# A graph network's relation stage on groups of 11 tiles, with its edge dots moved to layer 1

## The diff under test

The relation stage takes layer 3's groups: a group's 11 tiles go through in four steps of 3, 3, 3 and 2 tiles, and a tile that reaches over two blocks enters the sums of both (19 sum products in a group). Its four steps share two PSUM banks of two blocks each, and VectorE adds a pair's sums to X, which before went in by a product with the identity. The types of a group are gathered as one row for each group; TensorE spreads that row over 90 partitions by one bf16 product, and ScalarE makes the turned one-hot of it with Abs and Relu, in place of VectorE's compares and TensorE's transposes. The edge dots leave GpSimd and the degree stage: VectorE makes them in layer 1, in eight pieces at steps 4 to 7 and 12 to 15, from a ring of four buffers that SyncE fills. They are gathered for the groups in layer 3.

```diff
+ATTR = 4
+ATTR_LOADS = (0, 1, 2, 3, 8, 9, 10, 11)
+DOT_STEPS = (4, 5, 6, 7, 12, 13, 14, 15)
...
-                        for tile, tab in ((lanes_i[0], dst_tab), (lanes_w, w_tab), (lanes_i[1], src_tab),
-                                          (lanes_i[2], type_tab)):
+                        for tile, tab in ((lanes_i[0], dst_tab), (lanes_w, w_tab), (lanes_i[1], src_tab)):
...
-                        pool.wait_ge(s_vrel, 1)
-                        a3 = attr[:, :].rearrange("p (t f) -> p t f", f=C)
-                        for h in range(TP):
-                            pool.dma_start(attr[:, :], edge_attr.rearrange("(p t) f -> p (t f)", t=ET)
-                                           [:, h * TE * C:(h + 1) * TE * C]).then_inc(s_attr, 16)
-                            pool.wait_ge(s_attr, 16 * (h + 1))
-                            pool.tensor_tensor(a3, a3, v_rel[0:EP, C:2 * C].rearrange("p (a f) -> p a f", a=1)
-                                               .broadcast_to([EP, TE, C]), ALU.mult).then_inc(s_prod, 1)
-                            pool.wait_ge(s_prod, 4 * h + 1)
-                            for k, n in enumerate((C // 2, C // 4, C // 8)):
-                                pool.tensor_tensor(a3[:, :, 0:n], a3[:, :, 0:n], a3[:, :, n:2 * n], ALU.add
-                                                   ).then_inc(s_prod, 1)
-                                pool.wait_ge(s_prod, 4 * h + 2 + k)
-                            pool.tensor_tensor(te_e[:, h * TE:(h + 1) * TE], a3[:, :, 0], a3[:, :, 1], ALU.add
-                                               ).then_inc(s_dot, 1)
-                            pool.wait_ge(s_dot, h + 1)
-                        pool.dma_start(te_tab[0:E].rearrange("(p t) -> p t", t=ET), te_e[:, :]).then_inc(s_tes, 16)
-                        hold(pool, s_tes, 16)
-                        for q in range(NQ):
...
+                            if not narrow and b.static and b.n in ATTR_LOADS:
+                                k = ATTR_LOADS.index(b.n)
+                                if k >= ATTR:
+                                    sp.wait_ge(s_dot, k - ATTR + 1)
+                                start_in_parts(sp, attr[:, k % ATTR, :], edge_attr.rearrange("(p t) f -> p (t f)", t=ET)
+                                               [:, k * TE * C:(k + 1) * TE * C], s_attr[k % ATTR])
...
+                        def edge_dots(h):
+                            a3 = attr[:, h % ATTR, :].rearrange("p (t f) -> p t f", f=C)
+                            dve.wait_ge(s_attr[h % ATTR], PARTS * (h // ATTR + 1))
+                            dve.tensor_tensor(a3, a3, v_rel[0:EP, C:2 * C].rearrange("p (a f) -> p a f", a=1)
+                                              .broadcast_to([EP, TE, C]), ALU.mult).then_inc(s_prod, 1)
+                            dve.wait_ge(s_prod, h + 1)
+                            dve.tensor_reduce(te_e[:, h * TE:(h + 1) * TE], a3, AX.X, ALU.add).then_inc(s_dot, 1)
...
+                            if not narrow and t.static and t.n in DOT_STEPS:
+                                edge_dots(DOT_STEPS.index(t.n))
...
+                        if r.static and r.n == 4:
+                            pool.indirect_dma_start(
+                                out=lanes_d[:, :], out_offset=None, in_=te_tab.rearrange("(a e) -> a e", a=1),
+                                in_offset=bass.IndirectOffsetOnAxis(ap=begin_i[0:GROUPS, NQ:NQ + 1], axis=1)
+                                ).then_inc(s_gl, 16)
...
+            TQ = tuple((lo, min(lo + G, GT)) for lo in range(0, GT, G))
+            HELD = [[k for k, (lo, n) in enumerate(TILE_BLOCKS) if lo <= u < lo + n] for u in range(UNROLL)]
+            WIDEST = max(HOT_AT[hi] - HOT_AT[lo] for lo, hi in TQ)
...
+            def tiles_of(b):
+                lo, hi = TQ[b.slot]
+                return lo, hi, hi - lo
...
+                    def onehot(b):
+                        lo, hi, n = tiles_of(b)
+                        hold(act, s_sc, b.n + 1)
+                        if b.from_(4):
+                            hold(act, s_mm, b.n - 3)
+                        for g in range(n):
+                            first, count = TILE_BLOCKS[lo + g]
+                            at = HOT_AT[lo + g] - HOT_AT[lo]
+                            ins = act.activation(oh[:, b.slot, at:at + count * BP], nodes[:, first * BP:(first + count) * BP],
+                                                 ACT.Abs, scale=-1.0, bias=sc[:, b.slot, g, PLACE:PLACE + 1])
+                        ins.then_inc(s_far, 1)
+                        hold(act, s_far, b.n + 1)
+                        width = HOT_AT[hi] - HOT_AT[lo]
+                        act.activation(oh[:, b.slot, 0:width], oh[:, b.slot, 0:width], ACT.Relu, scale=-1.0,
+                                       bias=ones[:, 0:1]).then_inc(s_oh, 1)
...
+                            act.activation(typT[:, t.par, 0:n * P], p_t[0:R, t.par, 0:n * P], ACT.Abs, scale=-1.0,
+                                           bias=part[0:R, 0:1]).then_inc(s_tf, 1)
+                            hold(act, s_tf, t.n + 1)
+                            act.activation(typT[:, t.par, 0:n * P], typT[:, t.par, 0:n * P], ACT.Relu, scale=-1.0,
+                                           bias=ones[0:R, 0:1]).then_inc(s_tc, 1)
...
-                        for g in range(G):
-                            ins = dve.tensor_scalar(typ[:, b.par, g, :], nodes[:, 0:R], sc[:, b.slot, RT + g:RT + g + 1],
-                                                    ones[:, 0:1], ALU.is_equal, ALU.mult)
-                        ins.then_inc(s_ty, 1)
...
+                        a4, first = pair_of(b)
                         dve.wait_ge(s_mm, b.n + 1)
-                        dve.tensor_tensor(d_u[:, b.par, :, :], a4[:, :, 1, :], spread(drow3[:, bass.ds(b.n, 1), :].rearrange("p b c -> p (b c)"), BP, COLS, C),
+                        dve.tensor_tensor(d_u[:, :, :], a4[:, :, 1, :],
+                                          spread(drow3[:, bass.ds(first, 2), :].rearrange("p b c -> p (b c)"), BP, 2 * COLS, C),
                                           ALU.mult).then_inc(s_du, 1)
...
+                    def join_sums(b):
+                        a4, first = pair_of(b)
+                        dve.wait_ge(s_du, b.round * 2 + (1 + b.slot // 2))
+                        dve.tensor_tensor(a4[:, :, 0, :], a4[:, :, 0, :], d_u[:, :, :], ALU.add).then_inc(s_js, 1)
...
+                        x3 = X[:, bass.ds(first * BC, 2 * BC)].rearrange("p (n f) -> p n f", f=C)
+                        dve.wait_ge(s_js, b.round * 2 + (1 + b.slot // 2))
+                        dve.tensor_tensor(x3, x3, a4[:, :, 0, :], ALU.add).then_inc(s_f, 1)
...
+                    def sums(b):
+                        lo, hi, n = tiles_of(b)
+                        hold(pe, s_m, b.n + 1)
+                        hold(pe, s_oh, b.n + 1)
+                        if b.slot < 2 and b.from_(UNROLL):
+                            hold(pe, s_f, b.round * 2 - 1 + b.slot)
+                        for k in range(lo, hi):
+                            first, count = TILE_BLOCKS[k]
+                            for u in range(first, first + count):
+                                at = HOT_AT[k] - HOT_AT[lo] + (u - first) * BP
+                                mm = pe.matmul(acc[0:BP, u // 2, u % 2 * 2 * BC:(u % 2 + 1) * 2 * BC],
+                                               oh[:, b.slot, at:at + BP],
+                                               msgx[:, b.par, k - lo, :, :].rearrange("p c f -> p (c f)"),
+                                               start=u % 2 == 0 and k == HELD[u][0], stop=u % 2 == 1 and k == HELD[u][-1])
+                        mm.then_inc(s_mm, 1)
+
...
-                                mm = pe.transpose(p_t[0:R, t.par, g * P:(g + 1) * P], typ[:, t.par, g, :], ident[:, :])
-                            mm.then_inc(s_tt, 1)
...
+                            lo, hi, n = tiles_of(t)
+                            pe.matmul(p_t[0:R, t.par, 0:n * P], pick[:, bass.ds(t.round, 1)].broadcast_to([GROUPS, R]),
+                                      types_h[:, lo * P:hi * P], start=True, stop=True).then_inc(s_tt, 1)
...
```

More of the change, by code:

```diff
@@ L506, in _ @@
                         variance(LN_FIRST - 1)
-                        dve.wait_ge(s_lanes, 16 * 4 * NQ)
-                        for k in range(3):
+                        dve.wait_ge(s_lanes, 16 * 3 * NQ)
+                        for k in range(2):
                             dve.tensor_copy(lanes_f[k], lanes_i[k][:, :, :]).then_inc(s_lf, 1)
@@ L576, in _ @@
                         mm.then_inc(s_cT, 1)
-                        for k, tile in enumerate((lanes_f[0], lanes_w[:, :, :], lanes_f[1], lanes_f[2])):
-                            pe.wait_ge(s_lf, (1, 1, 2, 3)[k])
+                        for k, tile in enumerate((lanes_f[0], lanes_w[:, :, :], lanes_f[1])):
+                            pe.wait_ge(s_lf, (1, 1, 2)[k])
                             for g in range(G):
```

(119 more changed lines are left out.)

138 lines of the change are left out of this document (59 added, 79 removed).

## What the kernel has to compute

```python
def _L1_gnn_ref(h, he, Ws, Wa, weight, w_comp, src, dst, rel_type):
    V = weight.reshape(in_dim, num_bases, out_dim)
    W_rel = jnp.matmul(w_comp, V).reshape(num_rels, in_dim, out_dim)
    h_src = h[src]
    z_src = h_src @ Ws.T
    z_dst = h[dst] @ Ws.T
    z_e = he @ Ws.T
    e = jnp.concatenate([z_src, z_e, z_dst], axis=1) @ Wa.T
    msg = jnp.einsum('ei,eio->eo', h_src, W_rel[rel_type]) * e
    return jax.ops.segment_sum(msg, dst, num_segments=n_nodes)

h = jnp.maximum(_layernorm(x, axis=-1), 0.0)
x = x + _L0_gnn_ref(h, edge_index, edge_weight, w0, b0, w1, b1, w2, b2, w3, b3)
h = jnp.maximum(_layernorm(x, axis=-1), 0.0)
x = x + _L1_gnn_ref(h, edge_attr_16, Ws, Wa, weight, w_comp, src, dst, edge_type_90)
```

## The kernel as it stood

| what | before |
|---|---|
| median of 3 runs | 3314.4 us (3310.07 to 3325.29) |
| profiled execution | 3307.58 us, span 3305.8 us |
| busy: PE / DVE / ACT / POOL | 2581.9 / 2114.4 / 1302.2 / 2345.8 us |
| last chain | POOL gathers of the relation stage 9% and issue 7% of the span |
| relation stage, 2700 to 3000 us | PE 232.04, DVE 291.55, ACT 183.21, POOL 227.11 us busy, granted clock 0.99 |
| layer 3, 2160 to 2500 us | PE 203.36, DVE 186.07, ACT 174.15, POOL 257.42 us busy, granted clock 0.50 |
| layer 1, 1000 to 1300 us | PE 292.36, DVE 181.46, POOL 227.47 us busy, DMA share 0.80 |
| degree stage's comparison (L736) | 40 times, 2054 ns in the mean |

### Profiler output for the unedited kernel

The page is one execution under the profiler, slowest core; times in us unless marked ns, Lnnn a source line. Parts: engine busy times, 40 slices in busy tenths (PEclk is TensorE's granted clock), DMA queues, the critical chain, the costliest instruction groups (busy, mean ns, idle before and its releaser), DMA issues. The chain is left out here.

```text
span 3305.8 us, 76188 instructions
## 1 busy us (share of the span) xinstructions
PE 2581.9 (78%) x17798; PEld 2402.3 (73%) x17798; DVE 2114.4 (64%) x5082; ACT 1302.2 (39%) x4174; POOL 2345.8 (71%) x2438
## 2 busy tenths in 40 slices
PE   1447888888799999998999999655555557777777
PEld 0437888888799999997999999555555556666666
DVE  7975555555566566654444444355555569999999
ACT  2203444444322222222222222345555536666665
POOL 1637777777577777767777777677777757777776
PEclk9999999999899999998999999755555569999999
DMA  6142333333487878875555555211111111111111
GB/s 114 29 98 69 91 94 91 93 94 91 134 223 223 223 222 222 221 208 146 144 152 149 149 146 149 59 18 19 19 19 19 19 18 17 18 17 18 17 18 18
DMA packets 282417, 321.35 MB, mean 97 GB/s; under 512 B 162534, under 2 KB 185420, under 8 KB 282299
## 3 DMA queue, kind: packets, MB, share of 16 engines
q1 hardware_dynamic: 179589, 187.64, 21.0%
q0 software_dynamic: 77200, 81.02, 14.8%
q10 hardware_dynamic: 25574, 52.09, 4.1%
HBM read 191.39 MB, written 129.92 MB: 97 GB/s over the span
## 5 line engine op out<-in xcount | busy, mean ns | idle before, releaser
L1051 POOL DMA_INDIRECT l_rows<-t,l_idx x960 | 914.2, 952 | 331.3 <-issue 268.2
L1505 DVE TENSOR_SCALAR l_oh<-l_nodes_by_column,l_scalars 127x365 f32<-127x365 f32 (+2 forms) x960 | 505.2, 581 | 559.2 <-PE l_p_sum L1547 546.3
L1547 PE MATMUL l_p_sum<-l_oh,l_rows 128*128 128x219 f32 (+5 forms) x3840 | 682.3, 327 | 42.4 <-DMA l_rows<-t,l_idx 33.7
L1547 PEld LDWEIGHTS l_p_sum<-l_oh,l_rows 128*128 128x128 f32 x3840 | 616.1, 191 | 101.3 <-issue 63.9
L1051 POOL DMA_INDIRECT rl_rows<-h_and_dot,rl_idx x480 | 454.5, 947 | 173.9 <-issue 143.5
L1051 POOL DMA_INDIRECT l_rows<-y_narrow,l_idx x480 | 457.7, 954 | 146.3 <-issue 132.9
L1585 ACT ACTIVATE l_hiddenT<-l_p_sum 128x375 f32<-128x375 f32 (+1 forms) x640 | 241.4, 429 | 806.1 <-PE l_p_sum L1547 788.0
L1652 POOL DMA_INDIRECT l_rows<-y_narrow,l_idx x440 | 419.7, 954 | 148.6 <-issue 133.8
L1764 PE MATMUL l_acc<-l_rowx,l_oh 128*125 128x80 f32 x1520 | 329.5, 417 | 242.7 <-DVE l_rowx L1688 242.7
L1764 PEld LDWEIGHTS l_acc<-l_rowx,l_oh 128*125 128x125 f32 x1520 | 322.2, 331 | 249.9 <-issue 249.9
L1557 PE MATMUL l_p_z<-W,l_hiddenT 128*125 128x128 f32 (+1 forms) x3200 | 395.1, 265 | 0.2
(11 more groups left out here) (229 smaller groups left out, 4052.5 us busy)
## 6 DMA issues: line engine op xcount, KB each, us to landing
l_own<-t SPq DMA_DIRECT2D x320, 280.0 KB
t<-l_post SPq DMA_DIRECT2D x160, 280.0 KB
t<-l_post ACTq DMA_DIRECT2D x160, 280.0 KB
l_rows<-t,l_idx POOLq DMA_INDIRECT x960
l_rows<-y_narrow,l_idx POOLq DMA_INDIRECT x920
l_own<-t SPq DMA_DIRECT2D x320, 32.5 KB
rl_rows<-h_and_dot,rl_idx POOLq DMA_INDIRECT x480, 2.4
h_and_dot<-l_h SPq DMA_DIRECT2D x40, 166.0 KB
```

What stands on the lines that cost most here:

```text
L1051: pool.indirect_dma_start(out=rows[:, b.slot, g, :], out_offset=None, in_=tab, in_offset=bass.IndirectOffsetOnAxis(ap=idx[:, b.slot, g:g + ...
L1505: ins = dve.tensor_scalar(hot(b.par, g, 0, LIVE), nodes_cp[0:LIVE, :, lo // COLS:hi // COLS], sc[0:LIVE, b.slot, D0 + g:D0 + g + 1], sc[0: ...
L1547: mm = pe.matmul(sum_bank(b.par, k, lo // COLS, hi // COLS), rows[:, b.slot, g, :], hot(b.par, g)[:, first:last, :], start=False, stop=g = ...
```

## Timing with the edit

Faster: a run takes 1.1% less time than it did.

The changed kernel takes 3276.2 us (3274.5 to 3280.0), the kernel before 3313.0 us in the same comparison: ratio 0.9887, 95% interval 0.9865 to 0.9909, 36.8 us less. The profiled execution has a span of 3273.8 us, against 3305.8.

What follows compares the result with a forecast made beforehand. The prediction took GpSimd's gathers to bound the relation stage and VectorE the degree stage. Its terms, -45 (relation stage), -11 (degree stage) and +4 (added work), sum to -52 us: 3262 us, range 3244 to 3287.

Steps and rivals of the forecast that it cites:

- the largest term: Relation stage: 11 gathers in place of 12 over 40 groups, 50 us less; with 5 us allowed for waits, 45 us saved.
- its 11: Degree stage: VectorE's comparison faster without GpSimd's edge dots beside it; 13 us come back, counted as 11.
- GpSimd's gathers as the pace: Relation stage: gathers 1.25 us apart hold it before and after; a group falls from 15.0 to 13.75 us.
- the wrong neighbour: Relation stage: ScalarE replaces VectorE just beside GpSimd, at 13.1 us a group, less some overlap, against GpSimd's 13.75.
- 11.6 busy us a group: Relation stage: TensorE's busy time in a group, becoming about 23 us if the granted clock stays at 0.5.
- 5 us for waits: Relation stage: allowance in all for waits, taking the saving from 50 to 45 us.
- The clock rival: Relation stage: layer 3's granted clock of 0.5 stays, run near 3630 us; slower by over 0.5% got 0.03.
- the 13 worked out: Degree stage: 40 comparisons each 0.33 us shorter, from 2.05 us in the mean to 1.72.
- put at 4 us: Layer 1's eight products and sums of about 1 us each, plus two new gathers, cost 4 us.

## Looking back

### Why the time fell by 37 us and not by 52

The direction and the time held (3262 us forecast, 3276.2 measured, inside the range of 3244 to 3287); the mechanism of the largest term, 45 us for the relation stage, did not: that stage gave 19.2 us. That the time still lies in the range is owed to the width of the range and to the degree stage, which gave 5.6 us more than its 11, and not to the account of the relation stage. What was gained came from the relation stage (11 gathers in place of 12, a group in 14.4 us in place of 15.0: 19.2 us) and from the degree stage (16.6 us). By stages the two profiled executions differ by 32.0 us, the medians by 36.8; the 4.8 us between the two are given to no stage.

**The main cause of the gain that failed to come: uneven steps, not any engine's amount of work.** The forecast took GpSimd's gathers as the pace of the relation stage before and after, 11 instead of 12 in a group, 13.75 instead of 15.0 us. It was the pace before; in the changed kernel a group took 14.4 us in the mean. TensorE picks the matrices of a step, VectorE turns them into messages in 3.1 us, and TensorE fills that time with its next step. The four steps of a group hold 5, 6, 6 and 2 sum products, and the one with 2 products is over in 2.5 us. VectorE's messages were ready 0.9 us after it, and TensorE went on 0.45 us later: it stood 1.33 us in every group. With the tiles cut 3, 3, 2, 3 in place of 3, 3, 3, 2, the same work in steps of 5, 6, 4 and 4 products, the kernel took 3246.9 us, 27 to 29 us less than as changed (by the ratios and by the times), the stand was gone, and the 440 gathers spread over 551.3 us against 575.2. That is the pace that the forecast had assumed.

**The clock made the stand dearer.** After a stand, in one group of four or five, the granted clock fell to 0.50 (1.2 instead of 2.4 GHz) for some 3 us, and that group took 15.67 us in place of 14.08. With four products that nothing reads put in the gap, the stand shrank to 0.46 us, the clock stayed at 1.00, and the kernel took 3267.8 us against 3277.0 beside it: 9.3 us back for more work. The gathers' spread splits the loss: of 24.6 us (575.9 with the stand, 551.3 with even steps), 11.0 went when the gap was filled and the falls ceased, and 13.6 more only with the even cut. The Trainium skill, "TensorE: Matmul & The Clock Gate", section "A second HAM failure mode: psum-queue depth-cycling", says of a bf16 kernel that cycles through PSUM banks that TensorE's frequent small stands between groups of products make the clock gate swing between its two levels. This trace, in fp32, agrees: 0.50 behind stands of 1.33 us, 1.00 with the gap filled or the steps even, where no stand was over 0.8 us.

**The forecast looked at the wrong neighbour.** It put ScalarE next to GpSimd, at 13.1 us a group. ScalarE was 86% busy, but with one of its two passes over the types left out it fell to 70% and the stage's gathers took 575.6 us, against 575.2. For TensorE it had 11.6 busy us a group, what the kernel before shows; the changed one has 12.6 (87% of 14.4). That sheer work is not the cause either: with even steps TensorE is 92% busy and the gathers keep GpSimd's pace. One attempt to shorten VectorE's answer brought no gain: with its operations on the sums put behind the messages the kernel took 3273.0 us, the stand shrank by only 0.13 us and a second one of 0.62 us came up. The step that failed is summing busy time for each engine and allowing 5 us for waits, without setting each step's length on TensorE (2.5 us for the short one) beside the time VectorE's answer takes (3.1 us).

**The clock rival did not happen as put.** The fear was that the granted clock of 0.5 which layer 3 leaves would last, and the run end near 3630 us. The clock was back at 1.00 from 2720 us on, with short falls only.

**The degree stage gave 16.6 us, not 11.** The forecast was that VectorE's comparison gets faster once GpSimd's arithmetic for the edge dots has left the stage. The mechanism was right: beside GpSimd's arithmetic VectorE's comparison took up to 3.392 us and 2.05 in the mean, and without it 1.72 at most. The stretch from first to last comparison shrank from 120.8 to 106.6 us, 14.2, close to the 13 worked out; another 2.3 us came ahead of it, in the setup. That the setup has one list less to gather may be the reason; no run tried it alone. The term was sized low by taking 2 us off the 13 and leaving the setup out. In the kernel before, with that arithmetic alone left out and the loads kept, the run took 3293.5 us against 3310.2 and the first layer began 12.0 us earlier, so the main part is the arithmetic and not the loads. The Trainium skill, "GPSIMD Engine Reference", section "1. Specifications", says that GpSimd shares its SBUF interface with VectorE and contends with instructions that have two SBUF inputs; the comparison is such a one, and the trace agrees (up to 3.392 us beside GpSimd, 1.72 alone).

**The cost elsewhere was about as forecast.** Eight pairs of VectorE operations, 0.98 and 0.99 us each, in layer 1 and two small gathers were put at 4 us; the stages from layer 1 to the end of layer 3 grew by 3.6 us in the profiles. Profiles of kernels that are the same there differ by up to 10 us, so the size is compatible and not proven. That there is a cost shows: from the first gather of layer 1 to that of layer 3 all six profiles with the dots in layer 1 took 1240.3 to 1249.5 us, the two without them 1234.9 and 1237.7. In the relation stage 5.2 us more lay behind the last gather than before; with even steps it was 0.7 us (13.1 us to the end of the span, against 12.4).

### What to carry to other kernels

When two engines answer each other in steps, compare each short step with the other engine's reply, not the sum with the sum: with steps of 5, 6, 6 and 2 products the gathers of the stage spread over 24 us more than with 5, 6, 4 and 4 of the same work. A stand of TensorE may cost more than its own length, so look at the granted clock right behind it. Plain arithmetic on GpSimd can have a price on VectorE even when GpSimd is off the path itself: here 0.33 us in the mean for each of 40 comparisons.

### What the runs showed of the hardware that was not expected

- The granted clock fell behind stands of only 1.33 us in a stage where TensorE was 87% busy, while the kernel before, 77% busy in that stage with stands of at most 1.2 us, kept 1.00. The length of the stand alone doesn't tell the two apart: with VectorE's operations put behind the messages the longest stands were 1.20 us, and the clock still fell. Which of the stands it falls after (one in four or five) is open; it was not tried.
- Putting 1.04 us of useless products into each group made the run 9.3 us shorter.
- The contention of GpSimd and VectorE went both ways in the kernel before: the same small GpSimd addition (L672) took 0.27 us at 106.20 and 1.75 us at 120.63, beside a comparison that ran its 1.72 us from 120.53.
- The profile names VectorE's last addition to X (3010.88) as what ended the stand. That is inferred, and the kernel's semaphores say otherwise: the first sums of a group wait for the addition of the first two blocks of the group before, which began at 3003.77. What came last of all that they wait for is the messages, at 3010.96. With that addition moved behind the messages, the stand is put down to them (1.20 us) and is nearly as long.
